# Cells of a fixed order set further apart, twin buffers, and one bank for both halves of a second product

## The edit

The points in time of many cells move. Empty places (`None`) go between cells of the mixers that need each other; the cells of the attention's front, of its step from probabilities to context, of the routing and of the experts get other distances; some cells are split, so that what one engine makes and what another does with it stand at different points (`keep`, `x_split`, `f_split_q`, `f_split_k`, `s_scale`, halves of `s_stats` and `s_norm`). The last round of experts gets its own order, in which a tile's second product stands behind the first product of the next tile. The turned tile `tT_s`, the output tile `y_sb` and the gathered rows `y_g` become twins, with semaphores to match, so that one can be filled while the other is read. The two halves of a tile's second product go into one bank as one group of 16 products with one signal, and ACT copies both with one instruction. A weight slot is loaded again only after POOL has added the bias that lies in it. The arithmetic stays as it is.

```diff
@@ -141,28 +141,29 @@
 
 
 def when_retention(n):
-    first, span = n - 1.25, 0.70
-    names = [("r_stats",), ("r_newton",), ("r_normal",), ("r_turn",), ("r_q",), ("r_k",), ("r_v",), ("r_kt",),
+    first, span = n - 1.25, 0.76
+    names = [("r_stats",), ("r_newton",), None, ("r_normal",), None, ("r_turn",), ("r_q",), ("r_k",), ("r_v",), ("r_kt",),
...
-             ("r_gn", 0), ("r_gn", 1), ("r_gn", 2), ("r_gn", 3), ("r_out",)]
-    return [(first + span * i / len(names), (name[0], n, *name[1:])) for i, name in enumerate(names)]
+             ("r_gn", 0), None, ("r_gn", 1), ("r_gn", 2), None, ("r_gn", 3), None, ("r_out",)]
+    return [(first + span * i / len(names), (name[0], n, *name[1:])) for i, name in enumerate(names) if name]
 
 
 def when_scan(n):
-    first, span = n - 1.25, 0.70
-    names = [("r_stats",), ("r_newton",), ("r_normal",), ("r_turn",), ("s_gate",), ("s_recip",), ("s_psi",),
-             ("s_rot", 0), ("s_rot", 1), ("s_scan", 0), ("s_scan", 1), ("s_back", 0), ("s_back", 1), ("s_phi",),
-             ("s_turn", 0), ("s_turn", 1), ("s_stats",), ("s_newton",), ("s_norm", 0), ("s_norm", 1), ("s_out",)]
-    return [(first + span * i / len(names), (name[0], n, *name[1:])) for i, name in enumerate(names)]
+    first, span = n - 1.25, 0.76
+    names = [("r_stats",), ("r_newton",), None, ("r_normal",), None, ("r_turn",), ("s_gate",), ("s_recip",), ("s_psi",),
+             ("s_rot", 0), ("s_rot", 1), ("s_scan", 0), None, ("s_scan", 1), ("s_back", 0), ("s_back", 1), ("s_phi",),
+             ("s_turn", 0), None, ("s_turn", 1), ("s_stats", 0), ("s_stats", 1), ("s_newton",), None, ("s_scale",),
+             ("s_norm", 0), ("s_norm", 1), ("s_norm", 2), ("s_norm", 3), ("s_out",)]
+    return [(first + span * i / len(names), (name[0], n, *name[1:])) for i, name in enumerate(names) if name]
 
 
 def when_front(n):
-    out = [(n - 0.48, ("f_stats", n)), (n - 0.46, ("f_newton", n)), (n - 0.44, ("f_normal", n, 0)),
-           (n - 0.43, ("f_normal", n, 1)), (n - 0.40, ("f_turn", n)), (n - 0.37, ("f_q", n)), (n - 0.345, ("f_k", n)),
-           (n - 0.32, ("f_v", n))]
+    out = [(n - 0.475, ("f_stats", n)), (n - 0.455, ("f_newton", n)), (n - 0.42, ("f_normal", n, 0)),
+           (n - 0.41, ("f_normal", n, 1)), (n - 0.39, ("f_turn", n)), (n - 0.365, ("f_q", n)), (n - 0.345, ("f_k", n)),
+           (n - 0.34, ("f_split_q", n)), (n - 0.315, ("f_v", n)), (n - 0.305, ("f_split_k", n))]
     for t in range(NG):
         at = n + (t - 1) / 4
         out.append((at - 0.012, ("f_spread", n, t)))
@@ -179,18 +180,19 @@
         for kt in range(TT):
             step, here = TT * t + kt, at + (BURST + (1 - BURST) * kt / TT) / 4
             out.append((here, ("s", n, step, 0)))
-            if step:
-                out.append((here + 0.005, ("pv", n, step - 1)))
             out.append((here + (1 - BURST) / TT / 8, ("s", n, step, 1)))
-            if kt == 1 and t:
-                out.append((here + 0.03, ("turn_out", n, t - 1)))
-    return out + [(n + 1.004, ("pv", n, STEPS - 1)), (n + 1.018, ("turn_out", n, NG - 1)), (n + 1.034, ("ctx", n)),
-                  (n + 1.05, ("proj", n))]
+            if kt:
+                out.append((here + (1 - BURST) / TT / 8 + 0.005, ("pv", n, step - 1)))
+            elif t:
+                out += [(at + 0.02, ("pv", n, step - 1)), (here + 0.005, ("keep", n, t - 1)),
+                        (here + 0.035, ("turn_out", n, t - 1))]
+    return out + [(n + 1.01, ("pv", n, STEPS - 1)), (n + 1.022, ("keep", n, NG - 1)),
+                  (n + 1.034, ("turn_out", n, NG - 1)), (n + 1.05, ("ctx", n)), (n + 1.068, ("proj", n))]
 
 
 def when_routing(r):
-    names = (("g_stats", 0.065), ("g_newton", 0.08), ("g_normal", 0.095), ("g_turn", 0.12), ("g_logits", 0.145),
-             ("g_pick", 0.165), ("g_weigh", 0.185))
+    names = (("g_stats", 0.085), ("g_newton", 0.105), ("g_normal", 0.14), ("g_turn", 0.17), ("g_logits", 0.195),
+             ("g_pick", 0.215), ("g_weigh", 0.245))
     return [(r + 1 + at, (name, r)) for name, at in names]
 
 
@@ -201,18 +203,24 @@
 
 def when_experts(m):
     b = 2 * m + 1
-    out = [(b + 1.215, ("k_rank", m))]
-    out += [(b + 1.25 + 0.0115 * i, ("scatter", m, i)) for i in range(4 * TT)]
+    out = [(b + 1.27, ("k_rank", m))]
+    out += [(b + 1.305 + 0.0115 * i, ("scatter", m, i)) for i in range(4 * TT)]
     for s in range(TILES):
+        if m == RUNS // 2 - 1:
+            at = burst(m, 0) + 0.1 * s
+            out += [(at - 0.25, ("w_load", m, s)), (at - 0.16, ("x_load", m, s)), (at - 0.09, ("x_turn", m, s)),
+                    (at - 0.085, ("x_split", m, s)), (at, ("hid", m, s, 0)), (at + 0.02, ("hid", m, s, 1)),
+                    (at + 0.13, ("out", m, s)), (at + 0.145, ("y_store", m, s))]
+            continue
         at, odd = burst(m, s // 2), s % 2
         out.append((at - (0.1 if odd else 0.23), ("w_load", m, s)))
         out.append((at - 0.14 + 0.01 * odd, ("x_load", m, s)))
         out.append((at - 0.08 + 0.03 * odd, ("x_turn", m, s)))
+        out.append((at - 0.05 + 0.03 * odd, ("x_split", m, s)))
         for h in range(2):
             out.append((at + BURST * (2 * odd + h + 0.25) / 4 / 4, ("hid", m, s, h)))
-            last = at + (BURST + (1 - BURST) * (2 * odd + h + 0.35) / 4) / 4
-            out.append((last, ("out", m, s, h)))
-        out.append((last + 0.02, ("y_store", m, s)))
+        last = at + (BURST + (1 - BURST) * (2 * odd + 1.35) / 4) / 4
+        out += [(last, ("out", m, s)), (last + 0.02, ("y_store", m, s))]
     for k in range(2):
         out += [(b + 3.69 + 0.13 * k + 0.011 * i, ("y_get", 2 * m + k, i)) for i in range(2 * TT)]
         out.append((b + 3.82 + 0.13 * k, ("combine", 2 * m + k)))
...
-        tT_s = sb("tT_s", [P, TILE])
+        tT_s = sb("tT_s", [P, 2, TILE])
         t_hi = sb("t_hi", [P, 2, TILE], F32R)
         t_lo = sb("t_lo", [P, 2, TILE], F32R)
-        y_sb = sb("y_sb", [P, HALVES * C])
-        y_g = sb("y_g", [P, 2, TT, C])
+        y_sb = sb("y_sb", [P, 2, HALVES * C])
+        y_g = sb("y_g", [P, 2, 2, TT, C])
...
 
-            def output(m, s, h):
+            def output(m, s):
                 tile = TILES * m + s
-                if h == 0:
-                    pe.wait_ge(act_freed, act_ring.count("hid", m, s, 1))
-                dst = for_act("out", m, s, h)
-                for c in range(HC):
-                    w2 = w_rows[:, tile % W_SLOTS, 2 * NHID + P * c:2 * NHID + P * (c + 1)].bitcast(F32)
-                    last = pe.matmul(dst[:, 0:P], hid[:, tile % 2, c, P * h:P * (h + 1)], w2,
-                                     start=(c == 0), stop=(c == HC - 1))
+                pe.wait_ge(act_freed, act_ring.count("hid", m, s, 1))
+                dst = for_act("out", m, s)
+                for h in range(HALVES):
+                    for c in range(HC):
+                        w2 = w_rows[:, tile % W_SLOTS, 2 * NHID + P * c:2 * NHID + P * (c + 1)].bitcast(F32)
+                        last = pe.matmul(dst[:, P * h:P * (h + 1)], hid[:, tile % 2, c, P * h:P * (h + 1)], w2,
...
-            def pv(n, step):
-                if step % TT == TT - 1:
-                    act.wait_ge(a_pv, NG * n + step // TT + 1)
-                    act.copy(head_out[:], X[:]).then_inc(a_kept, 1)
+            def keep(n, t):
+                act.wait_ge(a_pv, NG * n + t + 1)
+                act.copy(head_out[:], X[:]).then_inc(a_kept, 1)
...
-            def output(m, s, h):
+            def output(m, s):
                 tile = TILES * m + s
-                src = filled("out", m, s, h)[:, 0:C]
-                if h == 0 and tile:
-                    act.wait_ge(y_out, 16 * tile)
-                act.copy(y_sb[:, C * h:C * (h + 1)], src).then_inc(act_freed, 1)
+                src = filled("out", m, s)[:, 0:HALVES * C]
+                if tile >= 2:
+                    act.wait_ge(y_out[tile % 2], 16 * (tile // 2))
+                act.copy(y_sb[:, tile % 2, :], src).then_inc(act_freed, 1)
```

More of the change, by code:

```diff
@@ L421, in build @@
         y_kept = sem("y_kept")
-        y_out = sem("y_out")
-        y_in, combined = sem("y_in"), sem("combined")
+        y_out = [sem(f"y_out{i}") for i in range(2)]
+        y_in, combined = [sem(f"y_in{i}") for i in range(2)], sem("combined")
         def retentions(n):
@@ L780, in hidden @@
                 last.then_inc(act_filled, 1)
-            def output(m, s, h):
+            def output(m, s):
                 tile = TILES * m + s
-                if h == 0:
-                    pe.wait_ge(act_freed, act_ring.count("hid", m, s, 1))
-                dst = for_act("out", m, s, h)
-                for c in range(HC):
-                    w2 = w_rows[:, tile % W_SLOTS, 2 * NHID + P * c:2 * NHID + P * (c + 1)].bitcast(F32)
-                    last = pe.matmul(dst[:, 0:P], hid[:, tile % 2, c, P * h:P * (h + 1)], w2,
-                                     start=(c == 0), stop=(c == HC - 1))
+                pe.wait_ge(act_freed, act_ring.count("hid", m, s, 1))
```

(85 more changed lines are left out.)

## The computation

```python
x = L0_attn_a_x                                  # (16, 512, 128)
x = x + retention(_layernorm(x))
x = x + ffn(_layernorm(x))
x = x + scan(_layernorm(x))
x = x + ffn(_layernorm(x))

def ffn(x):                                      # 16 heads, 8 experts, 2 for each token
    h = x + attention(layer_norm(x, ln1_w, ln1_b), w_qkv, b_qkv, w_o, b_o)
    return h + moe_ff(layer_norm(h, ln2_w, ln2_b), w_gate, w1, b1, w2, b2)

def moe_ff(x):
    probs = softmax(t @ w_gate); tw, ti = top_k(probs, 2); tw = tw / sum(tw)
    for e in range(8):
        we = sum(where(ti == e, tw, 0.0))
        h = gelu(t @ w1[e] + b1[e]) @ w2[e] + b2[e]
        out = out + we[:, None] * h
```

## The kernel as it stood

| what | before |
|---|---|
| time, median of 3 runs (lowest to highest) | 4222.97 us (4222.05 to 4230.52) |
| profiled execution, its own time | 4230.06 us |
| profiled execution, span of the trace | 4228.2 us |
| PE busy | 3532.6 us (84%) |
| DVE busy | 2638.7 us (62%) |
| ACT busy | 2538.5 us (60%) |
| POOL busy | 1732.5 us (41%) |
| mean granted clock of PE | 0.896 |

### Profiler output for the unedited kernel

How to read it: one execution, slowest core, us unless ns; L and a number is a source line. 1 busy time by engine, 2 the same in 40 slices (tenths; PEclk the granted TensorE clock), 3 DMA queues, 4 the chain that set the end, 5 groups by cost and what they waited for, 6 DMA issues and landing times.

```text
span 4228.2 us, 66325 instructions
## 1 busy us (share of the span) xinstructions
PE 3532.6 (84%) x24880; PEld 2195.3 (52%) x24880; DVE 2638.7 (62%) x5618; ACT 2538.5 (60%) x4979; POOL 1732.5 (41%) x2148
## 2 busy tenths in 40 slices
PE   4788998889878798898989989898898888888855
PEld 3445665546445455554645546555464444444544
DVE  4667666665776766666666676566667766666410
ACT  1445666666556576665666666666665566666732
POOL 1113234352544635434363443435344453535254
PEclk8888999989899898898989989999998898988977
DMA  5001222222222222222222222222222222222334
GB/s 166 1 1 39 69 72 84 72 84 77 66 81 78 84 79 74 91 65 86 72 85 87 69 83 67 88 76 86 78 68 84 72 87 74 81 81 69 107 108 136
DMA packets 213795, 330.34 MB, mean 78 GB/s; under 512 B 23912, under 2 KB 170472, under 8 KB 213352
## 3 DMA queue, kind: packets, MB, share of 16 engines
q0 software_dynamic: 50944, 238.57, 17.2%
q1 hardware_dynamic: 162536, 87.53, 7.2%
HBM read 265.46 MB, written 63.19 MB: 78 GB/s over the span
## 4 chain that ended last, share of the span: by engine, by line
PE 49%; DVE 19%; ACT 13%; POOL 11%; issue 6%; DMA 1%; POOLq 0%; DVEq 0%; ACTq 0%
PE bank L720 8%; PE bank L789 8%; PE bank L708 7%; DVE neg_max L1166 6%; POOL y_g L1415 4%; ACT hid L897 3%; ACT probs L864 3%; DVE tn L941 2%; ACT L897 2%; PE two L632 2%; POOL xs L1376 2%; PE bank L536 2%; PE bank L777 1%; PE bank L566 1%; POOL r_small L1301 1%
## 5 line engine op out<-in xcount | busy, mean ns | idle before, releaser
L1166 DVE TENSOR_REDUCE neg_max<-two 128x2 fp32r<-128x1024 f32 x1024 | 1244.6, 1222 | 751.8 <-PE two L688 745.1
L864 ACT ACTIVATE probs<-bank 128x512 f32<-128x512 f32 x2048 | 1098.1, 606 | 305.5 <-PE bank L708 302.4
L708 PE MATMUL bank<-Qs,Km 32*128 32x512 f32 x2048 | 696.4, 516 | 89.0 <-ACT y_sb L906 30.3
L789 PEld LDWEIGHTS bank<-w_rows,hid 128*128 128x128 f32 x3840 | 526.6, 213 | 316.6 <-ACT probs L864 145.5
L720 PE MATMUL bank<-probs,val 128*32 128x512 f32 x4096 | 615.9, 677 | 0.8 <-ACT probs L864 0.2
L789 PE MATMUL bank<-w_rows,hid 128*128 128x128 f32 x3840 | 606.2, 308 | 11.3 <-ACT y_sb L906 9.5
L688 PE MATMUL two<-Km,Qs 32*128 32x512 f32 x2048 | 540.3, 521 | 88.7 <-DVE neg_max L1166 86.6
L906 ACT COPY y_sb<-bank 128x128 f32<-128x128 f32 x480 | 129.9, 271 | 685.2 <-PE bank L789 584.0
L1397 POOL TENSOR_TENSOR t_lo<-tT_s,t_hi 128x256 fp32r<-128x256 f32 x240 | 174.3, 726 | 805.1 <-DVE t_hi L1262 804.4
L708 PEld LDWEIGHTS bank<-Qs,Km 32*128 32x128 f32 x2048 | 272.3, 189 | 421.3 <-ACT probs L864 149.7
L897 ACT ACTIVATE hid<-bank,w_rows 128x256 f32<-128x256 f32 x960 | 384.9, 476 | 64.0 <-PE bank L779 54.9
(11 more groups left out here) (261 smaller groups left out, 5981.0 us busy)
## 6 DMA issues: line engine op xcount, KB each, us to landing
xg<-xs SPq DMA_DIRECT2D x240, 128.0 KB
ys<-y_sb SPq DMA_DIRECT2D x240, 128.0 KB, 1.8
x<-in_x SPq DMA_DIRECT2D x16, 256.0 KB, 4.8
xs<-tn,row_of POOLq DMA_INDIRECT x256
y_g<-ys,row_of POOLq DMA_INDIRECT x256
out<-x SPq DMA_DIRECT2D x16, 256.0 KB, 2.5
xs<-x SPq DMA_DIRECT2D x4, 960.0 KB, 13.9
w_rows<-all_w,w_row_of POOLq DMA_INDIRECT x240, 5.3
```

Source lines behind the costliest of these rows:

```text
L708: pe.matmul(for_act("s", n, step, g)[:], Km[rows, t % 2, P * kt:P * (kt + 1)], Qs[rows, t % 2, :], start=True, stop=True).then_inc(act_fil ...
L789: last = pe.matmul(dst[:, 0:P], hid[:, tile % 2, c, P * h:P * (h + 1)], w2, start=(c == 0), stop=(c == HC - 1))
L864: act.activation(probs[:, step % 2, g, :], filled("s", n, step, g)[:], ACT.Exp, scale=SCALE).then_inc(act_freed, 1)
L1166: dve.tensor_reduce(neg_max[:, t % 2, qt, cols], filled("max", n, t, qt, half)[:].rearrange("p (g k) -> p g k", g=2), AX_X, ALU.max, negat ...
```

## Timing with the edit

The kernel now needs 3.3% more time.

The changed kernel takes 4366.95 us (median of 4 runs, 4363.06 to 4367.12), against 4223.17 us for the kernel before, with one more run of it: 1.0327 times as long, 95% interval 1.0312 to 1.0342. It is slower, by about 3.3%.

A forecast was written before the change was run, and what follows sets the result against it. PE sets the pace, idle some 454 us of about 3400 us of steady work, where most of the gain lies. Sum: 4223 - 100 - 25 - 20 - 20 = 4058 us, between 3940 and 4190.

The forecast's parts named there:

- the wait of the routing transpose: PE's 133.2 us wait for DVE's normalised tokens: path lengthened by about 4 us per pass, nearly the whole wait; 100 us off.
- the mixer's normalisation: It stops PE for 64.4 us, 32.2 us at once in the start, where nothing can be put between; 25 us off.
- the tail: Last experts only: tiles now overlap and ACT no longer waits 96.6 us for its output tile's store; 20 us off.
- The many smaller stops: PE's many smaller stops: counted as half won and half moved elsewhere, zero net.
- 20 us off the score products: They lose 89.0 us, 30.3 to the second product's copy; one copy instead of two, later probabilities times values.
- the forecast's slower case: About 4290 us if waits were handed on, later ranking cost 7 us and each 16-product group 0.25 us; slower: 0.11.

## Review

### Why the prediction was wrong

The forecast was 4058 us, between 3940 and 4190, and 4367 were measured. The main cause is that two moves of the change took away what had kept PE supplied, and that PE lost clock as well as time there: the split of an expert tile into its high and low parts was set later, and so was the first half of the experts' second product. With the split put back at its old point, the second product again in two halves at theirs, and all else of the change kept, the kernel took 4161.66 us: these two parts cost 205 us, and the rest of the change won about 65 us.

**What held.** The forecast took 100 us off the wait of the routing transpose; it fell by 89 (133.2 to 43.9 us). It took 25 us off the mixer's normalisation; its wait fell by 32 (64.4 to 32.2 us), down to the one long stop in the start. It took 20 us off the tail; from the last exponential of attention to the end it is 19.8 us shorter (197.8 to 178.0 us), and ACT's wait for the store of its output tile is gone. But a wait that shrinks isn't all time won: with the two moves taken back the kernel was about 65 us below the kernel before, and not 165. Four smaller stops grew by 142 us in that run as well, among them the transpose of the attention's front, from 6.5 to 52.7 us.

**The step that failed: "The many smaller stops I count as half won and half moved elsewhere, zero net."** Some were won in full: 54 us before the query with its maximum, 53 us before the products under the maximum. But the change also shortened distances, and the forecast has no term for these. The split into high and low parts was cut from the transpose and set 0.03 of a pass later, while the first product that reads it stayed where it was. Its stop grew from 28.3 to 138.4 us. With the split alone put back, it was 34.4 us, and the kernel took 4244 us in place of 4367. The transpose of the attention's front is likely a third such case: the change cut the distance from DVE's normalising to it from 0.03 to 0.02 of a pass, and its stop grew from 6.5 to 46.0 us. No run put that back.

**The second step that failed: 20 us off the score products.** The forecast read the change there as one copy less for ACT and later products of probabilities times values. The idle time before the score products grew from 89.0 to 180.3 us. At the start of a quarter ACT loads the table of the exponential for 1.28 us, and before the change PE spent that time on 8 products of probabilities times values and 8 of the experts' second product, which need nothing from ACT just then. The change moved the former ahead of the quarter's score products and the latter 0.05 of a pass later; PE was left with score products, which need ACT's banks, and stopped for up to 1.4 us. With the second product in two groups at their old points the wait for probabilities was 50.9 us instead of 131.0 and the kernel took 4229 us; with two groups that both stood at the late point it was 132.6 us and 4334 us. So the place is the cause, worth about 104 us. The size of the group, for which the forecast's slower case counted 0.25 us for each of 240 groups, 60 us in all, costs about 33 us. What moving probabilities times values alone costs stays open: the run that put it back made a new wait of 138.5 us for the copy of the context. That the table load is what has to be covered is read from the timelines; no run took the load itself away.

The Trainium skill, "ScalarE: Activation LUTs", section "What ACT_TABLE_LOAD costs", gives 1283 ns for the load, and this trace agrees with 1.28 us. It adds a drain of about 1380 ns; here ACT's first exponential started 1.31 us after the end of the last GELU (2321.59 to 2322.90), so no such drain shows.

**What was not in the sum at all: the clock.** The forecast priced stops by their length. Of the 132.9 us more of span, 93.4 are busy time for the same products, and 1204 us in place of 879 ran at the lower level. Of PE's busy time, 1019 us lay in those stretches, 653 before. After the stop at the table load the clock went to 0.50 for 6.8 us, and 16 products took 3.78 us, which take 2.05 us at full clock elsewhere in the same trace. The sum of idle time doesn't tell this: it grew by 6% only, while the clock's records hold 118 stretches at the lower level before and 169 after. Of ACT's loads of the exponential's table that began at full clock, 91 of 111 were followed by a fall within 6 us, and 11 of 116 before the change. That the stops bring the falls is read from this order of events; no run changed the clock by itself.

"TensorE: Matmul & The Clock Gate" of the Trainium skill, section "A second HAM failure mode: psum-queue depth-cycling", tells of another kernel in which frequent short idle times between groups of products made the clock go up and down; this trace agrees, with stops of 0.42 and 1.41 us ahead of a fall.

### What to carry to other kernels

In a fixed order of cells, distance given to one pair is taken from another: list for every moved cell both the cell that feeds it and the cell that it feeds. Where ACT changes its table, keep work for PE there that doesn't go through ACT. And compare the granted clock beside the busy share: here PE's idle time grew by 39.5 us, and its busy time for the same products by 93.4.

### What the runs showed that was not expected

The stops of PE cost more than their length, since the lower clock came behind them. With the split put back alone, PE's idle time fell by only 34 us, but its busy time by 77 us for the same products. All 59 waits of the first product shown as "issue" were waits for POOL, which had ended 0.1 us before. And with the first half of the second product back under the table load, the clock still fell behind 55 of 108 loads (91 of 111 without it); why it does so there was not followed up.
